# Pairwise dots: loads of three units in a ring of two, with loads near both ends in parts

## The diff under test

Two units are loaded first, in four half-unit parts, and the other 126 in 42 loads of three units (6 MB), in a ring of two buffers. Loads 0, 1 and 40 come unit by unit, and the last one (41) in half units, each part with its own semaphore; the loads between come whole. A load is issued when the load two before it has been read. The ring holds six units as before. The last two units are stored one by one instead of together.

```diff
-UNITS_PER_LOAD = 2
-LOADS = UNITS // UNITS_PER_LOAD
+FIRST_UNITS = 2
+UNITS_PER_LOAD = 3
+LOADS = (UNITS - FIRST_UNITS) // UNITS_PER_LOAD
-LOAD_RING = 3
+LOAD_RING = 2
+PARTED_LOADS = [0, 1, LOADS - 2]
...
-            for unit in range(UNITS_PER_LOAD):
-                dots(LOAD_RING - 1, unit, 0, lambda part: pe.wait_ge(first_loaded[part], 16))
+            for u in range(FIRST_UNITS):
+                dots(LOAD_RING - 1, u, u % SLOTS, u, lambda half: pe.wait_ge(first_loaded[u * HALVES + half], 16))
             with pe.Fori(0, PE_TURNS) as turn:
                 for b in range(LOAD_RING):
...
+                    for u in range(UNITS_PER_LOAD):
+                        def wait_half(half):
+                            if half == 0:
+                                pe.wait_ge(x_loaded[b][u], turn * 16 + 16)
+                            elif b == LOAD_RING - 1:
+                                pe.wait_ge(half_loaded[u], turn * 16 + 16)
...
-            wait_packed(UNITS)
-            act.dma_start(last_out, last[:, :, :].rearrange("p n c -> p (n c)")).then_inc(last_stored, 16)
+                wait_packed(UNITS - LAST_UNITS + n + 1)
+                act.dma_start(last_out[n], last[:, n, :]).then_inc(last_stored[n], 16)
...
-            load_parts(0, LOAD_RING - 1, first_loaded)
-            for n in range(1, LOADS):
-                b = (n - 1) % LOAD_RING
-                read = (n - LOAD_RING + 1) * UNITS_PER_LOAD
+            for n in range(FIRST_UNITS * HALVES):
+                load(LOAD_RING - 1, first_x, half(n), first_loaded[n])
+            for n in range(LOADS):
+                b = n % LOAD_RING
+                read = FIRST_UNITS + (n - LOAD_RING + 1) * UNITS_PER_LOAD
                 if read > 0:
                     sp.wait_ge(dots_ready, read)
...
+                if n == LOADS - 1:
+                    for u in range(UNITS_PER_LOAD):
+                        load(b, later_x[n], half(u * HALVES), x_loaded[b][u])
+                        load(b, later_x[n], half(u * HALVES + 1), half_loaded[u])
+                elif n in PARTED_LOADS:
+                    for u in range(UNITS_PER_LOAD):
+                        load(b, later_x[n], slice(u * UNIT_COLS, (u + 1) * UNIT_COLS), x_loaded[b][u])
                 else:
-                    load_parts(n, b, [x_loaded[b]] + later_loaded)
+                    load(b, later_x[n], slice(0, LOAD_COLS), x_loaded[b][0])
+                    for u in range(1, UNITS_PER_LOAD):
+                        sp.sem_inc(x_loaded[b][u], 16)
```

More of the change, by code:

```diff
@@ L31 @@
 DIAGONAL = FEATS + 1
-UNITS_PER_LOAD = 2
-LOADS = UNITS // UNITS_PER_LOAD
+FIRST_UNITS = 2
+UNITS_PER_LOAD = 3
+LOADS = (UNITS - FIRST_UNITS) // UNITS_PER_LOAD
 LOAD_COLS = UNITS_PER_LOAD * UNIT_COLS
-LOAD_RING = 3
-PARTS = 4
-PART_COLS = LOAD_COLS // PARTS
-TILES_PER_PART = PART_COLS // TILE_COLS
+LOAD_RING = 2
+HALVES = 2
+HALF_COLS = UNIT_COLS // HALVES
 PE_TURN = LOAD_RING * UNITS_PER_LOAD
-PE_TURNS = (LOADS - 1) // LOAD_RING
+PE_TURNS = LOADS // LOAD_RING
+PARTED_LOADS = [0, 1, LOADS - 2]
 UNITS_PER_GROUP = 14
@@ L50, with pairwise_dots_kernel @@
 GROUP_TURNS = GROUPS // PACKS
-def pairwise_dots_kernel(nc: bass.Bass, x_dram: bass.AP, out: bass.AP, last_out: bass.AP):
+def pairwise_dots_kernel(nc: bass.Bass, first_x: bass.AP, later_x: bass.AP, out: bass.AP, last_out: bass.AP):
     fp32 = mybir.dt.float32
@@ L65, in pairwise_dots_kernel @@
         gram = ctx.enter_context(nc.psum_tensor("gram", [PARTITIONS, SLOTS, UNIT_DOTS], fp32))
-        first_loaded = [sem(f"first_loaded{part}") for part in range(PARTS)]
-        x_loaded = [sem(f"x_loaded{b}") for b in range(LOAD_RING)]
-        later_loaded = [sem(f"later_loaded{part}") for part in range(1, PARTS)]
+        first_loaded = [sem(f"first_loaded{n}") for n in range(FIRST_UNITS * HALVES)]
+        x_loaded = [[sem(f"x_loaded{b}_{u}") for u in range(UNITS_PER_LOAD)] for b in range(LOAD_RING)]
+        half_loaded = [sem(f"half_loaded{u}") for u in range(UNITS_PER_LOAD)]
         dots_ready = sem("dots_ready")
@@ L78, in pairwise_dots_kernel @@
         stored = [sem(f"stored{b}") for b in range(PACKS)]
-        last_stored = sem("last_stored")
+        last_stored = [sem(f"last_stored{n}") for n in range(LAST_UNITS)]
         block = ctx.enter_context(nc.Block())
@@ L84, in _, with dots @@
         def _(pe):
-            def dots(b, unit, before, wait_part):
-                slot = unit % SLOTS
-                pe.wait_ge(squares_turned, (before + unit + 1) * MEMBERS)
+            def dots(b, unit, slot, before, wait_half):
+                pe.wait_ge(squares_turned, (before + 1) * MEMBERS)
                 for t in range(TILES_PER_UNIT):
-                    part, other = divmod(unit * TILES_PER_UNIT + t, TILES_PER_PART)
+                    half, other = divmod(t, TILES_PER_UNIT // HALVES)
@@ L92, in dots @@
                     if other == 0:
-                        wait_part(part)
-                    for half in range(TILE_COLS // PAIR_COLS):
-                        first = unit * UNIT_COLS + t * TILE_COLS + half * PAIR_COLS
+                        wait_half(half)
+                    for pair in range(TILE_COLS // PAIR_COLS):
+                        first = unit * UNIT_COLS + t * TILE_COLS + pair * PAIR_COLS
                         cols = slice(first, first + PAIR_COLS)
-                        own = gram[half * PAIR_COLS:(half + 1) * PAIR_COLS, slot, t * PAIR_COLS:(t + 1) * PAIR_COLS]
+                        own = gram[pair * PAIR_COLS:(pair + 1) * PAIR_COLS, slot, t * PAIR_COLS:(t + 1) * PAIR_COLS]
@@ L104, in _ @@
                 for b in range(LOAD_RING):
[L105 to L112, removed]
+                    for u in range(UNITS_PER_LOAD):
[4 more added lines that the diff above has]
+                                pe.wait_ge(half_loaded[u], turn * 16 + 16)
+                        unit = FIRST_UNITS + b * UNITS_PER_LOAD + u
+                        dots(b, u, unit % SLOTS, turn * PE_TURN + unit, wait_half)
@@ L172, in _, with load, half @@
-            load_parts(0, LOAD_RING - 1, first_loaded)
-            for n in range(1, LOADS):
-                b = (n - 1) % LOAD_RING
-                read = (n - LOAD_RING + 1) * UNITS_PER_LOAD
+            def load(b, from_x, cols, loaded):
+                sp.dma_start(x[:, b, cols], from_x[:, cols]).then_inc(loaded, 16)
+            def half(n):
+                return slice(n * HALF_COLS, (n + 1) * HALF_COLS)
+            for n in range(FIRST_UNITS * HALVES):
+                load(LOAD_RING - 1, first_x, half(n), first_loaded[n])
@@ L177, in _ @@
+            for n in range(LOADS):
+                b = n % LOAD_RING
+                read = FIRST_UNITS + (n - LOAD_RING + 1) * UNITS_PER_LOAD
                 if read > 0:
                     sp.wait_ge(dots_ready, read)
[L179 to L183, removed]
-                else:
-                    load_parts(n, b, [x_loaded[b]] + later_loaded)
+                if n == LOADS - 1:
[5 more added lines that the diff above has]
+                        load(b, later_x[n], slice(u * UNIT_COLS, (u + 1) * UNIT_COLS), x_loaded[b][u])
+                else:
+                    load(b, later_x[n], slice(0, LOAD_COLS), x_loaded[b][0])
+                    for u in range(1, UNITS_PER_LOAD):
+                        sp.sem_inc(x_loaded[b][u], 16)
+                if b == LOAD_RING - 1 and n < LOADS - 1:
+                    for u in range(UNITS_PER_LOAD):
+                        sp.sem_inc(half_loaded[u], 16)
@@ L186, in _ @@
             for b in range(PACKS):
                 sp.wait_ge(stored[b], (GROUPS + PACKS - 1 - b) // PACKS * 16 + 16)
-            sp.wait_ge(last_stored, 16)
+            for n in range(LAST_UNITS):
+                sp.wait_ge(last_stored[n], 16)
 def kernel(r_x):
@@ L215 @@
     dots = np.empty((UNITS, TILES_PER_UNIT, SAMPLES_PER_TILE, PAIRS), got["dots"].dtype)
-    parts = [(got["dots"], 0, GROUPS, UNITS_PER_GROUP), (got["last_dots"], UNITS - LAST_UNITS, 1, LAST_UNITS)]
+    parts = [(got["dots"], 0, GROUPS, UNITS_PER_GROUP), (got["last_dots"], UNITS - LAST_UNITS, LAST_UNITS, 1)]
     for found, first, groups, units in parts:
```

14 lines of the change are left out of this document (8 added, 6 removed).

## What the kernel has to compute

```python
def reference(r_x):                        # (16384, 32, 128) float32
    dot = jnp.einsum('bnd,bmd->bnm', r_x, r_x)
    iu, ju = jnp.triu_indices(32, k=1)
    return dot[:, iu, ju]                  # (16384, 496)
```

## Where the time went without the edit

| what | value |
|---|---|
| median of 3 runs | 716.5 us (715.11 to 717.0) |
| the profiled execution: its own time | 715.71 us |
| the profiled execution: its span | 713.9 us |
| TensorE matmul busy | 541.3 us (76%) |
| VectorE busy | 304.7 us (43%) |
| ScalarE busy | 326.7 us (46%) |
| mean granted TensorE clock | 0.904 |
| moved by DMA over the span | 301.10 MB, 422 GB/s |
| whole loads | 62 of 4096 KB, median 23.6 us from issue to landing |
| stores of a group | 9 of 3472 KB, median 22.4 us |
| the chain that ended last | DMA of x 65%, TensorE 32%, issue 2% |

### Profiler output for the unedited kernel

One profiled execution on the slowest core, in us unless ns is written; L12 is line 12 of the kernel. 1 busy time (PEld: TensorE's weight loads), 2 busy tenths in 40 slices (PEclk: granted clock), 3 DMA queues, 4 the chain that ended last, 5 costly groups with the idle time before them and its releaser, 6 DMA issues.

```text
span 713.9 us, 34737 instructions
## 1 busy us (share of the span) xinstructions
PE 541.3 (76%) x16384; PEld 534.2 (75%) x16384; DVE 304.7 (43%) x256; ACT 326.7 (46%) x516; POOL 0.2 (0%) x4
## 2 busy tenths in 40 slices
PE   5578966896787768875778678866888677867875
PEld 5578966896787768875778678866888677867875
DVE  1245533543255524453255234552544425524544
ACT  2244633554255534553355335562454435533545
POOL 0000000000000000000000000000000000000000
PEclk9789988998799969998899799997999989989999
DMA  9999999999999999999999999999999999999985
GB/s 381 437 405 395 439 407 427 431 433 431 440 424 430 431 440 430 430 431 437 431 430 433 431 435 428 431 431 440 424 430 436 435 430 430 433 433 434 428 355 233
DMA packets 11531, 301.10 MB, mean 422 GB/s; under 512 B 1280, under 2 KB 1280, under 8 KB 1408
## 3 DMA queue, kind: packets, MB, share of 16 engines
q1 hardware_dynamic: 10080, 268.44, 87.8%
q10 hardware_dynamic: 1440, 32.51, 10.6%
HBM read 268.44 MB, written 32.51 MB: 422 GB/s over the span
## 4 chain that ended last, share of the span: by engine, by line
DMA 65%; PE 32%; issue 2%; ACT 0%; SPq 0%; DVE 0%; DVEq 0%
DMA x<-x_cols 65%; PE gram L98 32%; ACT last L136 0%; SPq L170 0%; DVE turned L125 0%; DVEq L122 0%
## 5 line engine op out<-in xcount | busy, mean ns | idle before, releaser
L98 PE MATMUL gram<-x 128*64 128x64 f32 x16384 | 541.3, 234 | 164.4 <-DMA x<-x_cols 151.2
L98 PEld LDWEIGHTS gram<-x 128*64 128x64 f32 x16384 | 534.2, 149 | 171.4 <-issue 82.3
L136 ACT COPY packed<-turned 32x496 f32<-32x496 f32 x504 | 316.6, 628 | 376.3 <-DVE turned L125 370.2
L125 DVE STREAM_TRANSPOSE turned<-gram 128x1024 f32<-128x1024 f32 x256 | 304.7, 1229 | 403.5 <-PE gram L98 403.5
L136 ACT ACT_TABLE_LOAD x4 | 5.1, 1283 | 4.3 <-issue 3.1
L136 ACT COPY last<-turned 32x496 f32<-32x496 f32 x8 | 5.0, 626 | 2.4 <-DVE turned L125 2.3
L197 POOL MEMSET const-bfloat16-1.0<- 128x1 bf16 x1 | 0.1, 102 | 0.0
L197 POOL MEMSET const-uint8-127<- 128x1 uint8 x1 | 0.1, 102 | 0.0
L197 POOL MEMSET const-float32-1.0<- 128x1 f32 x1 | 0.1, 99 | 0.0
L197 POOL MEMSET const-float32-0.0<- 128x1 f32 x1 | 0.1, 98 | 0.2 <-issue 0.2
## 6 DMA issues: line engine op xcount, KB each, us to landing
x<-x_cols SPq DMA_DIRECT2D x62, 4096.0 KB, 23.6
dots<-packed ACTq DMA_DIRECT2D x9, 3472.0 KB, 22.4
x<-x_cols SPq DMA_DIRECT2D x8, 1024.0 KB, 12.5
last_dots<-last ACTq DMA_DIRECT2D x1, 496.0 KB, 3.7
```

What stands on the lines that cost most here:

```text
L98: done = nc.tensor.matmul(own, x[:, b, cols], x[:, b, cols], start=True, stop=True)
L125: nc.vector.transpose(rows, squares).then_inc(squares_turned, 1)
L136: done = nc.scalar.copy(to, after[:, :, 0:RUN])
```

## Forecast, written ahead of the run

The prediction took the kernel before to be bound by its transfers. About +16 us for late loads, -4 at the end and -2 at the start summed to +10 us; it gave 725 us, range 709 to 737.

## Measured

Slower: a run takes 4.1% more time than it did.

The changed kernel takes 745.34 us (median of 5 runs, 743.75 to 746.14) against 716.5 us before (5 runs, 715.11 to 717.0): 1.0408 times as long, with a 95% interval from 1.0388 to 1.0428.

A forecast was written before the change was run, and what follows sets the result against it.

The forecast's parts named there:

- the ring: Middle of the kernel: two buffers of three units release loads later, about 0.5 us a load over some 33 loads, about +16 us.
- Bound by transfers, and the change is one of slack: Middle: loads set the pace, two units arriving 9.71 us apart; six units fit in the ring before and after.
- A next load ready 13.9 us (fast) or 15.6 us (slow start) after the landing of the one before, against 14.6; a slow burst costs 1.0 us, in about every second load: Middle: TensorE's 11.5 or 13.2 us plus a transfer's delay, against 14.6 us of traffic; 0.5 us lost a load.
- its term for the delay of a transfer, 2.4 us: Delay of a transfer without its traffic, from the first quarter load: 4.9 us, of which 1 MB takes 2.4.
- The 9 loads with a store beside them lose nothing, the other 33 lose 16 us: Middle: stores fill the gap beside their loads; some 33 of 42 loads have none and lose 0.5 us each, about +16 us.
- Slow starts would be frequent, and about 13.2 us long: Middle: TensorE idles 3 us ahead of each load, so three units often start slow, taking about 13.2 us instead of 11.5.
- About -6 us at the ends, 4 of them at the last one: Both ends: an earlier last group's store gives about -4 us, finer parts at the start about -2 us.
- The predicted sum of +10 us: Whole kernel: about +16 us in the middle, -4 us at the end and -2 us at the start.

## Looking back

### Why the time grew more than predicted

The main cause is late release: the time grew by 28.8 us, and the prediction had this mechanism, but for the ring only half of its price. With two buffers of three units read only when whole, a buffer came free after TensorE's burst of 11.4 to 14.1 us on it, while the one load left in the queue holds 14.55 us of traffic; that is too late to keep the DMA engines fed. The ring cost 33.4 us: with two-unit loads in a ring of three and the same parts at both ends the kernel took 711.91 us, against 745.34. With each load in three parts, so that two units are read while the third is on its way, the same ring of two took 713.82 us.

In what follows, a burst is TensorE's work on one load; a load is asked for when the burst on the load two before it ends; how far ahead that is, is counted to the start of the next burst; and what a load costs is its distance from the load before it beyond 14.55 us, at which whole loads follow each other while the queue is full. Point by point:

- *Bound by transfers, and the change is one of slack:* right. Between 240 and 320 us the DMA moved 431 GB/s before and 400 after. Counted over the packet records, the 16 engines stood idle for 20.9 us in the mean between 75 and 702, against 0.04 between 85 and 690 before. And the engines that had run dry started slowly: a packet of 48 KB took 1.82 us at the median, and of the first sixteen after the hole at 302 us eleven took 2.2 to 3.3. So while busy they moved 420 GB/s instead of 431: for the 254.6 MB of that stretch 254.6/0.420 - 254.6/0.431 = some 15 us more.
- *A next load ready 13.9 us (fast) or 15.6 us (slow start) after the landing of the one before, against 14.6; a slow burst costs 1.0 us, in about every second load:* this step failed, by its term for the delay of a transfer, 2.4 us, taken from the first load of an empty queue. A load issued at 302.24 with the queue nearly dry landed 17.7 us later (319.92), 3.1 us beyond its traffic. And no load is free of cost that is asked for just 2.4 or 3.1 us ahead, since the engines don't run dry together: by the packet records all 16 were busy until 301.1, eight at 301.4 and two at 302.2, the load in flight landed at 303.86, and the first packets of the next one began at 303.2, 1.0 us after its issue. From these an estimate of the slack that would have kept all engines busy is 303.86 - 301.1 + 1.0 = 3.8 us. The runs agree: with a quarter of TensorE's work left out, of five releases 3.6 to 3.7 us ahead with no store in flight three still cost 1.2 to 1.5 us; in the changed kernel the five of 0.9 to 1.7 us, no store in flight either, cost 1.5 to 2.3, and one of 4.7 us cost nothing. So not the slow bursts alone were late. A burst at full clock, 11.42 us, leaves 14.55 - 11.42 - 0.14 = 3.0 us; where four wide matmuls on zeros behind each third unit kept the clock up, a full-clock burst that ended 3.2 us ahead cost 1.5 us. Two loads of the changed kernel without a store near took 31.4, 30.7 and 31.4 us (from 216.56, 303.90, 388.93), in the mean 2.05 more than 2 x 14.55, where the prediction had 1.0.
- *The 9 loads with a store beside them lose nothing, the other 33 lose 16 us:* missed as well, and by the count below it is where most of the price was missing. Three loads with a store took 55.9 us (247.97 to 303.90), 12.3 more than their own traffic; before, four with a store took 47.8 us (314.75 to 362.55), 9.0 more. So here too some 3 us were lost. The packets of a store began 6 to 17 us after the late release before it (issue at 332.89, the store's packets from 340.8), too late to fill the hole. Over the 36 loads that landed between 91 and 702 us, 15 had packets of a store beside them and lost 20.6 us beyond the traffic of both (16 such loads before: 4.9); the other 21 lost 16.0. That these come out at the predicted 16 us is luck: they were fewer, and each lost 0.76 us instead of 0.5. Both together made the ring's cost 33.4 us where 16 were predicted.
- *Slow starts would be frequent, and about 13.2 us long:* right (the prediction's own rows give 11.5 + 9.23 - 7.68 = 13.1). Of 37 bursts between the ends 22 were slow, 12.7 to 14.1 us, 15 took 11.42 at full clock (2.4 GHz). A slow one begins at the lower level: from 233 to 237 us, after 5.40 us of idle, the granted clock was 0.50 (1.2 GHz). From 202 to 406 us each that began after 3.77 us of idle or more was slow, each after 1.73 or less fast; elsewhere one was slow after 2.16 us and one fast after 3.14. A late load makes a long wait, this a slow burst, and this the next late load. Two wide matmuls on zeros behind each third unit left one burst in two slow (750.1 us), and four kept the clock up but took more of TensorE's time than a load's traffic leaves (753.72 us), so how much the clock adds stays open. It is not the cause alone: with a quarter of TensorE's work left out the mean clock was the lowest of all runs, 0.81, and the kernel took 716.99 us.
- *About -6 us at the ends, 4 of them at the last one:* right in kind, not in place. The parts and the separate last stores alone gave 716.1 - 711.91 = 4.2 us. In the profile of that run the last load landed at 697.56 us instead of 700.20, which is the gain of the start, 2.6 us; from there to the end of the span it was 12.9 us instead of 13.7. In the changed kernel the last group's store went out 3.4 us before TensorE's end (732.53 and 735.97), as before (702.25 and 705.70). The predicted sum of +10 us on 716.5 is 726.5, not the 725 given; this changes nothing here.

In the Trainium skill, "DMA: Bandwidth & Descriptors", section "Anatomy of one DMA — SWDGE (gpsimd) path", the fixed part of a transfer is about 2.0 us for transfers that GpSimd issues. Here, issued by SyncE, it was 3.1 us for 6 MB, and the slack that the queue wanted mostly more than 3.7. The same page of the Trainium skill, section "Rules for kernel authors", says to issue a DMA early, compute, and wait late. The run with all loads in parts agrees: its next load is issued 3.95 us after the last unit of the one before came, instead of 11.4 us or more, and it won back 31.5 us.

### What to carry to other kernels

The same bytes of ring can hold less slack. Count how long before the load in flight lands the next one is issued, with the whole burst of the reader in between, and want clearly more than the delay of one transfer: here 3.7 us were too few in three cases of five, and 4.7 enough. Where larger loads are wanted, let the reader begin on their parts, so that the last part's work alone stands between landing and release.

### What the runs showed of the hardware

- A DMA queue that runs dry loses more than the hole: of the first sixteen packets of 48 KB after one, eleven took 2.2 to 3.3 us instead of 1.82. And the 16 engines run dry one after another, here from 301.1 to 303.4 us.
- TensorE's loop of 6 units had no wait for issue beyond its first turns. With 64 small matmuls more (32 behind each third unit), the instruction queue moved 3.10 MB instead of 0.13, TensorE waited 255 us in issue, and the kernel took 1018.8 us.
- A small matmul's pace depended on where its results went. The kernel's own matmuls over 64 columns alternate between PSUM partitions 0 to 63 and 64 to 127; at full clock an instruction took 0.030 us (11.42 / 384), and their starts come in pairs some 6 ns apart. The small ones that were added all went to partitions 0 to 63, and theirs started 0.058 us apart at full clock. Over 512 columns, to the same partitions, it was 0.43 us ((3.60 - 1.88) / 4), about 7 times as much for 8 times the columns. So the added work cost twice what the kernel's own pace promised. That results for the two halves are worked on at once fits this, but no run was made to test it.
- With 24 instead of 32 tiles a unit TensorE's mean clock fell to 0.81 from 0.88, and its bursts shrank from 12.4 us in the mean only to between 9.8 and 11.2: less work gave back less time than its share.
